# A fused attention and expert kernel: moving the gathers, the gate and the bias parts in its tail, with two buffers for stored rows

## What was changed

- VectorE: the five operations that cut the expert biases move from the end of the last attention to behind the SwiGLU statistics of batch 1. The first half of batch 0's SwiGLU moves behind the two reciprocals.
- GpSimd: the first two gathers are issued ahead of the last batch's `norm_prepare` and of `rs3_pow(1)`, the other two ahead of `z_low(1)`. `z_low(2)` moves behind the power for the gathered rows.
- TensorE: the gate's product writes to bank 5 instead of bank 7 and is issued ahead of `z_t(2)` and `ffn_down(2)`; the wait on `hz_ready` goes to the transposition of the one-hot rows, which uses bank 7. `ffn_down(1)` is no longer cut in two around `z_t(2)`.
- VectorE and ScalarE: the lists are reordered to match. The gathered rows' statistics come ahead of `swiglu_norm(2)` and `swiglu(3)`.
- `sh` and `yo` have two buffers each, taken in turn by batch (the second ones in tiles that attention no longer uses), with a semaphore for each buffer; only batches 2 and 3 wait for a store.

```diff
@@ -139,7 +139,8 @@
...
         sg, hu, hz, zn = (kf[:, 0, 512 * 0:512 * 1], kf[:, 0, 512:1024], kf[:, 1, 0:512], kf[:, 1, 512:1024])
         sg, hu, hz, zn = (a.rearrange("p (t h) -> p t h", t=T) for a in (sg, hu, hz, zn))
-        sh, yo = (kf[:, n, :].rearrange("p (t d) -> p t d", t=T) for n in (2, 3))
+        sh2 = (kf[:, 2, :].rearrange("p (t d) -> p t d", t=T), kTf[:].rearrange("p k (n d) -> p (k n) d", d=D))
+        yo2 = (kf[:, 3, :].rearrange("p (t d) -> p t d", t=T), qTf[:].rearrange("p k (n d) -> p (k n) d", d=D))

         z_full = (kf_sum[:, 0:S], kf_sum[:, S:2 * S])
@@ -209,8 +210,9 @@
...
-        x1_stored, sh_stored, out_stored, xg_in, shg_in, scattered = (
-            sem(n) for n in ("x1_stored", "sh_stored", "out_stored", "xg_in", "shg_in", "scattered"))
+        x1_stored, xg_in, shg_in, scattered = (sem(n) for n in ("x1_stored", "xg_in", "shg_in", "scattered"))
+        sh_stored = (sem("sh_stored_even"), sem("sh_stored_odd"))
+        out_stored = (sem("out_stored_even"), sem("out_stored_odd"))

         consts_ready, tanh_ready, tbo_ready, bf_consts, parts, bf3_step = (
@@ -340,11 +342,11 @@
...
             with sp.Fori(1, NB) as b:
                 store_x1(b)
-            with sp.Fori(0, NB) as b:
-                sp.wait_ge(sh_ready, 2 * b + 4)
-                sp.dma_start(s2[:, bass.ds(b * T, T), :], sh).then_inc(sh_stored, 16)
-                sp.wait_ge(yo_ready, 2 * b + 4)
-                sp.dma_start(o[:, bass.ds(b * T, T), :], yo).then_inc(out_stored, 16)
+            for b in range(NB):
+                sp.wait_ge(sh_ready, 2 * b + 2)
+                sp.dma_start(s2[:, b * T:b * T + T, :], sh2[b % 2]).then_inc(sh_stored[b % 2], 16)
+                sp.wait_ge(yo_ready, 2 * b + 2)
+                sp.dma_start(o[:, b * T:b * T + T, :], yo2[b % 2]).then_inc(out_stored[b % 2], 16)
             sp.wait_ge(scattered, 16 * MT)

@@ -539,8 +541,9 @@
...
                 pe.wait_ge(x1_ready, 2 * NB)
                 for n in pairs:
-                    pe.wait_ge(sh_ready, 2 * b + 1 + n)
-                    pe.wait_ge(yo_ready, 2 * b + 1 + n)
+                    if b:
+                        pe.wait_ge(sh_ready, 2 * b - 1 + n)
+                        pe.wait_ge(yo_ready, 2 * b - 1 + n)
                     for t in (2 * n, 2 * n + 1):
                         dst = halves(bank[2 + n])[:, t % 2, :]
@@ -564,22 +567,20 @@
...
             z_t(1)
             up_again(3)
-            ffn_down(1, (0,))
-            z_t(2)
-            ffn_down(1, (1,))
-            ffn_down(2)
+            ffn_down(1)

             pe.wait_ge(xgn_ready, 1)
...
             pe.wait_ge(xg_full, KD)
             pe.wait_ge(in_wg, 16)
-            pe.wait_ge(hz_ready, 2 * NB)
             for t in range(MT):
                 for k in range(KD):
-                    last = pe.matmul(bank[7][:, t * (E + 1):(t + 1) * (E + 1)], full[:, k, t * P:(t + 1) * P],
+                    last = pe.matmul(bank[5][:, t * (E + 1):(t + 1) * (E + 1)], full[:, k, t * P:(t + 1) * P],
                                      wg_sb[:, k, :], start=(k == 0), stop=(k == KD - 1))
             last.then_inc(pe_gate, 1)
+            z_t(2)
+            ffn_down(2)
             z_t(NB - 1)

@@ -631,6 +632,7 @@
...
                 expert_up(0, j)
             pe.wait_ge(oh3_ready, 1)
+            pe.wait_ge(hz_ready, 2 * NB)
             bank7_bf = bank[7][:].bitcast(BF16)
             for t in range(MT):
@@ -641,7 +643,7 @@
...
             expert_bias(0)
             for j in range(2, EP):
-                pe.wait_ge(yo_ready, 2 * NB + 1 + j - 2)
+                pe.wait_ge(yo_ready, 2 * NB - 1 + j - 2)
                 expert_up(0, j)
                 expert_bias(j - 1)
@@ -659,9 +661,6 @@
...
         @block.scalar
         def _(act):
-
-            act.sem_inc(sh_ready, 2)
-            act.sem_inc(sh_stored, 16)

             def weight_hi(n):
@@ -791,8 +790,9 @@
...
                 for n in pairs:
                     act.wait_ge(pe_y, 2 * b + 1 + n)
-                    act.wait_ge(sh_stored, 16 * b + 16)
-                    act.activation(sh[:, 2 * n:2 * n + 2, :], halves(bank[2 + n]), ACT.Copy).then_inc(sh_ready, 1)
+                    if b >= 2:
+                        act.wait_ge(sh_stored[b % 2], 16)
+                    act.activation(sh2[b % 2][:, 2 * n:2 * n + 2, :], halves(bank[2 + n]), ACT.Copy).then_inc(sh_ready, 1)

             act.wait_ge(tanh_ready, 1)
@@ -808,22 +808,21 @@
...
             gate_sigmoid(2, 0)
             gate_sigmoid(2, 1)
+            shared_evac(0)
             rows_hi(NB + 3)
-            shared_evac(0)
             z_evac(1)
             gate_sigmoid(3, 0)
             gate_sigmoid(3, 1)
-            shared_evac(1, (0,))
-            z_evac(2)
-            shared_evac(1, (1,))
-            shared_evac(NB - 2)
+            shared_evac(1)
             for k in range(KD):
                 act.wait_ge(pe_xgt, k + 1)
...
             for k in range(KD):
                 act.activation(xgT2[0][:, k, :], bank[k][:], ACT.Copy).then_inc(xgT_hi, 1)
+            z_evac(2)
             act.wait_ge(gate_added, 1)
             act.activation(sc[:], lg[:], ACT.Sigmoid).then_inc(sc_ready, 1)
+            shared_evac(2)
             z_evac(NB - 1)
             act.wait_ge(pe_oht, 1)
@@ -931,8 +930,6 @@
...
                 dve.tensor_copy(dst, whole).then_inc(parts, 1)

-            dve.sem_inc(yo_ready, 2)
-            dve.sem_inc(out_stored, 16)
             dve.memset(neg_half[:], -0.5).then_inc(consts_ready, 1)
             dve.memset(ones_sb[:], 1.0).then_inc(consts_ready, 1)
@@ -1090,8 +1087,6 @@
...
                 elif b == 2:
                     shared_biases()
-                else:
-                    expert_biases()

             for b in range(NB):
@@ -1139,31 +1134,29 @@
...
             def shared_out(b, pairs=(0, 1)):
                 for n in pairs:
-                    dve.wait_ge(sh_ready, 2 * b + 3 + n)
-                    dve.wait_ge(out_stored, 16 * b + 16)
-                    dve.scalar_tensor_tensor(yo[:, 2 * n:2 * n + 2, :], halves(bank[2 + n]), tanh_g[:, 1:2],
+                    dve.wait_ge(sh_ready, 2 * b + 1 + n)
+                    if b >= 2:
+                        dve.wait_ge(out_stored[b % 2], 16)
+                    dve.scalar_tensor_tensor(yo2[b % 2][:, 2 * n:2 * n + 2, :], halves(bank[2 + n]), tanh_g[:, 1:2],
                                              x1[:, bass.ds(b * T + 2 * n, 2), :], ALU.mult, ALU.add).then_inc(yo_ready, 1)

-            swiglu(0, (0,))
             for c in range(KD):
                 normalise(NB - 1, c)
             output_lo(NB - 1)
-            swiglu(0, (1,))
+            swiglu(0)
             swiglu_stats(0)
             residual(NB - 1, (bank[2], bank[3]))
...
             x1_stats(NB - 1)
             swiglu_stats(1)
+            expert_biases()
             last_rows()
             swiglu_norm(1, False)
...
             shared_out(0)
             swiglu_stats(2)
-            swiglu_norm(2, False)
-            swiglu(3)
-            shared_out(1, (0,))

             step[0] = 0
@@ -1175,21 +1168,22 @@
...
             link(dve_g, dve.tensor_scalar(veg[:], mvg[:, :, 1], LN_EPS, None, ALU.add))
             link(dve_g, dve.tensor_scalar(nmg[:], mvg[:, :, 0], -1.0, None, ALU.mult))
-            shared_out(1, (1,))
+            swiglu_norm(2, False)
             dve.wait_ge(rsg_ready, 1)
             for t in range(MT):
                 last = dve.tensor_scalar(xgn[:, t, :], xg[:, t, :], nmg[:, t:t + 1], rsg[:, t:t + 1], ALU.add, ALU.mult)
             last.then_inc(xgn_ready, 1)
-            swiglu_stats(NB - 1)
+            swiglu(3)
+            shared_out(1)
             for k in range(KD):
                 dve.wait_ge(xg_full, k + 1)
                 dve.wait_ge(xgT_hi, k + 1)
                 low(xgT2[1][:, k, :], full[:, k, :], xgT2[0][:, k, :], xgT_ready)
+            dve.wait_ge(pe_gate, 1)
+            dve.tensor_tensor(lg[:], bank[5][:, 0:MT * (E + 1)].rearrange("p (t e) -> p t e", t=MT),
+                              bc(row2(R_GB, E + 1), MT), ALU.add).then_inc(gate_added, 1)
+            swiglu_stats(NB - 1)
             swiglu_norm(NB - 1, False)
-
-            dve.wait_ge(pe_gate, 1)
-            dve.tensor_tensor(lg[:], bank[7][:, 0:MT * (E + 1)].rearrange("p (t e) -> p t e", t=MT),
-                              bc(row2(R_GB, E + 1), MT), ALU.add).then_inc(gate_added, 1)
             shared_out(NB - 2, (0,))
             step[0] = 0
@@ -1367,19 +1361,19 @@
...
             rs3_pow(0)
             z_low(0)
-            norm_prepare(NB + 3)
-            rs3_pow(1)
             pool.wait_ge(x1_stored, 16 * NB)
             pool.wait_ge(idx_ready, 1)
             gather_x1(0)
             gather_x1(1)
-            z_low(1)
+            norm_prepare(NB + 3)
+            rs3_pow(1)
             gather_x1(2)
             gather_x1(3)
+            z_low(1)
             rs3_pow(2)
-            z_low(2)
```

(8 more changed lines are left out.)

## The program it belongs to

```python
# attention: linear attention with ReLU features, 16 heads of 16, 64 features
x = x + tanh(g_xattn) * attention(layernorm(x), ctx, ctx)      # num / (den + 1e-8) per head
h = layernorm(x)                                               # rows of the feed-forward block
# shared part, on all 2048 rows, H = 128
z = layernorm(silu(h @ sw1.T + sb1) * (h @ sw2.T + sb2)) * s_ln_g + s_ln_b
shared_out = z @ sw3.T + sb3
# expert part, on the M = 512 rows that index_b, index_t name
x_moe = h[index_b, index_t]
scores = sigmoid(x_moe @ eg_w.T + eg_b); top1 = argmax(scores + exp_bias)
w = softmax([sigmoid(x_moe @ sg_w.T), scores[top1]])
y = layernorm(silu(x_moe @ ew1[top1].T + eb1) * (x_moe @ ew2[top1].T + eb2)) @ ew3[top1].T + eb3
final = shared_out.at[index_b, index_t].set(shared_out[index_b, index_t] * w[0] + y * w[1])
out = x + tanh(g_ffn) * final
```

## Baseline

| | before |
|---|---|
| median time (3 runs) | 236.34 us (236.13 to 236.37) |
| profiled execution, own time | 236.91 us |
| its span in the profile | 235.1 us |
| PE busy | 182.1 us (77%) |
| DVE (VectorE) busy | 187.0 us (80%) |
| ACT (ScalarE) busy | 110.9 us (47%) |
| POOL (GpSimd) busy | 114.2 us (49%) |
| chain that ended last | DVE 48%, PE 28%, issue 8%, ACT 5%, DMA 5%, POOL 3% |

### One profiled run, no edit

How to read it: one execution, slowest core, us unless ns; L and a number is a source line. 1 busy time by engine, 2 the same in 40 slices (tenths; PEclk the granted TensorE clock), 3 DMA queues, 4 the chain that set the end, 5 groups by cost and what they waited for, 6 DMA issues and landing times.

```text
span 235.1 us, 4708 instructions
## 1 busy us (share of the span) xinstructions
PE 182.1 (77%) x1732; PEld 139.2 (59%) x1732; DVE 187.0 (80%) x419; ACT 110.9 (47%) x215; POOL 114.2 (49%) x124
## 2 busy tenths in 40 slices
PE   0696999869996899975999159956579999985900
PEld 0584765658565786655875049945477577763700
DVE  2677699987899977999479997796966467997991
ACT  3338955475543765437365350452353654544210
POOL 1067599004960049800920463465312367877871
PEclk9999999999999799999799758999976999999785
DMA  5998202600056000420020002034341611000001
GB/s 161 310 356 305 101 3 54 262 0 3 3 177 225 0 0 0 129 96 0 17 73 0 0 0 70 22 107 162 121 149 39 214 59 43 8 0 22 0 22 45
DMA packets 14224, 19.74 MB, mean 84 GB/s; under 512 B 1257, under 2 KB 11625, under 8 KB 14209
## 3 DMA queue, kind: packets, MB, share of 16 engines
q1 hardware_dynamic: 13312, 17.86, 22.7%
q0 software_dynamic: 608, 1.58, 2.0%
q10 hardware_dynamic: 288, 0.11, 0.2%
HBM read 11.16 MB, written 6.82 MB: 76 GB/s over the span
## 4 chain that ended last, share of the span: by engine, by line
DVE 48%; PE 28%; issue 8%; ACT 5%; DMA 5%; POOL 3%; SPq 0%; DVEq 0%; ACTq 0%; POOLq 0%
DVE at L1027 11%; PE bank L355 6%; DVE ews_lo L892 5%; PE bank L356 5%; PE bank L357 5%; PE bank L410 3%; DVE qf L1042 3%; PE bank L418 2%; PE bank L422 2%; DMA ctx_sb<-in_ctx_t 2%; DVE st L898 2%; DVE vv L1051 2%; DMA scratch_sh<-kf 2%; DVE at L1030 2%; DVE ctx_lo L892 1%
## 5 line engine op out<-in xcount | busy, mean ns | idle before, releaser
L1027 DVE RECIPROCAL at<-at 128x512 f32<-128x512 f32 x8 | 26.7, 3343 | 0.0
L1310 POOL TENSOR_TENSOR xnT_lo<-full,xnT_hi 128x512 fp32r<-128x512 f32 x10 | 12.7, 1287 | 14.6 <-ACT full L676 14.6
L703 ACT ACTIVATE ctx_hi<-at 128x512 fp32r<-128x512 f32 x8 | 5.0, 631 | 28.5 <-DVE at L1030 28.5
L1323 POOL TENSOR_SCALAR ctx_hi<-ctx_sb 128x1024 fp32r<-128x1024 f32 x3 | 3.2, 1055 | 31.5 <-PE bank L410 31.5
L1291 POOL TENSOR_TENSOR rs_cur<-ve,neg_half 128x4 f32<-128x4 f32 x8 | 9.7, 1212 | 14.9 <-issue 9.4
L355 PE MATMUL bank<-wo_hi,ctx_hi 128*128 128x256 f32 x32 | 10.7, 335 | 6.6 <-DVE ctx_lo L892 6.6
L1042 DVE TENSOR_SCALAR qf<-bank,cols_sb 128x512 f32<-128x512 f32 x16 | 11.3, 746 | 5.2 <-PE bank L410 5.2
L369 PE MATMUL bank<-ident_sb,xn 128*128 128x128 f32 x64 | 10.5, 316 | 6.1 <-ACT full L676 5.1
L725 ACT ACTIVATE qf<-bank,cols_sb 128x512 f32<-128x512 f32 x16 | 10.2, 692 | 9.6 <-PE bank L410 9.6
L434 PE MATMUL bank<-qf,kvd 128*32 128x512 f32 x128 | 14.6, 595 | 0.2 <-DVE kvd L1082 0.2
L355 PE MATMUL bank<-ews_hi,kT_hi 128*128 128x512 f32 x32 | 14.0, 438 | 0.6 <-DVE kf L1144 0.6
(11 more groups left out here) (237 smaller groups left out, 650.6 us busy)
## 6 DMA issues: line engine op xcount, KB each, us to landing
ew_st<-in_ew SPq DMA_DIRECT2D x4, 768.0 KB, 4.6
scratch_x<-xs SPq DMA_DIRECT2D x4, 512.0 KB, 4.3
scratch_sh<-kf SPq DMA_DIRECT2D x4, 512.0 KB, 3.0
out<-kf SPq DMA_DIRECT2D x4, 512.0 KB, 3.0
xs<-in_x SPq DMA_DIRECT2D x1, 1536.0 KB, 11.3
ctx_sb<-in_ctx_t SPq DMA_DIRECT2D x3, 512.0 KB, 4.8
x_cur<-xs SPq DMA_DIRECT2D x3, 512.0 KB, 4.0
ctx_sb<-in_ctx_t SPq DMA_DIRECT2D x2, 256.0 KB, 5.3
```

The costliest lines, as they stand in the source:

```text
L1027: dve.reciprocal(at[:, c, :], at[:, c, :]).then_inc(rden_ready, 1)
L1310: pool.tensor_tensor(pair[1][:, m, :], full[:, m, :], pair[0][:, m, :].bitcast(F32), ALU.subtract)\
```

## Measured

New time over old: 1.0108, so slower.

| | before | after |
|---|---|---|
| median of the first comparison (4 executions each) | 236.36 us (236.13 to 237.27) | 239.32 us (237.01 to 240.28) |
| ratio, 95% interval | | 1.0108 (1.0059 to 1.0158) |
| profiled execution, own time | 236.91 us | 237.01 us |
| its span | 235.1 us | 235.2 us |
| median with attention made alike in both (last experiment, 12 each) | 235.73 us | 236.88 us |

The ratios that are given against the kernel before leave out executions that lie more than 1.5% above the fastest of the same kernel; medians and ranges are of all executions. The profiled execution is the shortest of the four, and its span is that of before, so the 3 us between the medians can't be seen in it. Further runs were needed to find where they lie.

A forecast was written before the change was run, and what follows sets the result against it. One chain from 125 us on was taken to bound the kernel: VectorE to the gathered rows, TensorE's gate, VectorE's routing, experts. Routing stayed near 177.2 us, leaving 0.8 us from the second store wait: 235.5 us, range 233.8 to 236.9.

The forecast's parts named there:

- the gate ends near 170.5 us: TensorE's gate, its gathers issued earlier and both store waits gone: starts near 167, ends near 170.5 instead of 176.15 us.
- The chain behind the gate: Between gate and routing: batch 2's transposes and eviction, GpSimd's subtraction and power, normalisation, one output step; about 6.7 us.
- where it began before: VectorE's routing would begin near 177.2 us, the same time as in the kernel before.
- The bias parts, moved: VectorE's bias operations and half a SwiGLU go behind the reciprocals: first reciprocal some 3.6 us earlier, 0.6 to 0.8 left.
- the second store wait: Wait of 2.92 us before the last `yo` evictions; two buffers remove it, 0.8 us counted as gain.
- a little later than before: When `ffn_down(3)`, on which the last output steps hang without the store wait, would come; no size given.
- the way to the other side: TensorE idles for batch 2's `z_low`, experts start later, chain behind gate 1 us longer: 237.2 us; slower had 0.18.

The follow-up runs named there:

- last experiment: 26 unused products in each of attention's last three passes, added to the kernel before and the changed kernel: 235.73 us and 236.88 us, 12 executions each.

## Review

### Why the prediction was wrong

Forecast were 235.5 us and a gain; measured were 239.32 us, and 1.15 us of loss once attention was made alike in both kernels (236.88 against 235.73 us).

The main cause of the loss is the gate's new place ahead of batch 2's transposition. The gate is done earlier, but batch 2's transposition and down projection then run behind it on TensorE, and between the two TensorE waits for ScalarE's eviction and GpSimd's subtraction. What holds the end is the experts' third product on TensorE, from whose start it is 45.2 to 45.5 us to VectorE's last instruction in all ten traces. In the first traces the gate's product ended at 170.7 us instead of 176.15 us, and from there to the third product it took 13.8 us instead of 8.3 us: a transposition of 1.0 us, 2.88 us of waiting and 3.5 us of down projection were added, 7.4 us together, and only some 1.9 us came back: 1.5 us because the experts' first two products then ran at 2.4 GHz and no longer mostly at 1.2, and 0.3 us from the store wait. On the mean of three traces of each kernel the gate's result was taken 4.7 us sooner against the end of attention, and from there to the third product it took 5.0 us longer (13.8 against 8.8 us).

With batch 2's transposition and its eviction alone put back ahead of the gate, so that their wait overlaps the gate's work, the third product came 2.5 us sooner against the end of attention (60.22 against 62.70 us). The tail (from the end of attention to VectorE's last instruction) was 105.67 us, against 108.09 to 109.01 us in three traces of the changed kernel and 107.33 to 108.61 us in three of the kernel before. The median fell from 240.68 to 236.95 us, of which the one trace of the tail explains 2.4 to 3.3 us; it still only equalled the kernel before (ratio 1.0003, 0.9968 to 1.0038), so the order without the wait is no shown gain either. About 1 us of the loss is TensorE's clock, which stood at 1.2 GHz behind the wait: with 13 unused products put into it, the third product came 1.2 us sooner (61.53 against 62.70 us) and the tail was 107.03 us, though gate to routing stayed at 7.04 us.

Point by point:

- *The gathered rows come earlier and the gate ends near 170.5 us.* Right: 170.7 us. Against the end of attention, the rows were normalised 4.7 us sooner on the mean of three traces of each kernel.
- *The chain behind the gate takes about 6.7 us, so routing begins near 177.2 us.* Right in mechanism and size: 7.04 us in all five traces with this order and nothing between, and 177.79 us. The words "where it began before" were wrong: attention in this trace happened to end 0.7 us sooner than in the one of before (121.82 against 122.53 us), and against the end of attention routing came 1.56 us later (55.97 against 54.41 us). The routing was not what held the experts, though: with the 13 unused products it began at 55.81 us, hardly sooner, and the third product still came 1.2 us sooner.
- *The bias parts, moved, leave 0.6 to 0.8 us.* The first reciprocal did start about 3.6 us earlier against the end of attention. The kernel with the bias parts put back alone took 239.46 us and its tail was 108.55 us, among the changed kernel's 108.09 to 109.01 us: no gain of that size is to be seen.
- *What is left is the second store wait, 0.8 us of its 2.92 us as gain.* This is the step that failed in the sum. The wait was real but hardly alone: in the first trace the eviction that the same step needed ended 0.31 us before the store, and in the two other traces of the kernel before VectorE waited for the eviction and not for the store. From the start of batch 3's down projection to the experts' third product it took 2.9 us in that first trace, and 2.6 us in the other two and in all of the changed kernel, so the store wait was worth 0.3 us in one trace of three. Against this stands batch 3's down projection itself, which the prediction had "a little later than before" at no stated price: behind batch 2's wait and down projection on TensorE's list it began 1.1 us later against the end of attention in the first traces (60.1 against 59.0 us), and 0.45 us later on the mean of three each. TensorE's wait for GpSimd was named in the prediction as the way to the other side, at 237.2 us, 0.9 us above the kernel before. That was the right mechanism; that its size is near the measured 1.15 us is in part luck, since it went by a chain behind the gate 1 us longer than counted, and the chain was 0.3 us longer.
- *The range, 233.8 to 236.9 us.* This is the second step that failed. Its 235.5 us are the 236.34 us of three executions less 0.8, and it gave no room for the length of attention: of the 3 us between the first medians, 1.15 us were left with attention alike. The kernel before took 234.80 to 243.62 us in 81 executions. Attention, whose code the change leaves alone, took 121.5 to 127.4 us in the eight traces without added products there, by where TensorE's granted clock fell to 1.2 GHz: the changed kernel had 121.82 us of it in an execution of 237.01 us, and 125.37 us in one of 240.87 us, with tails of 108.09 and 108.43 us. This, and not the change, is the difference between those two executions. The Trainium skill, "TensorE: Matmul & The Clock Gate", Part 1, calls the moment at which the clock rises variable from run to run; the traces agree (0.87 and 0.62 of full clock from 78 to 84 us in two traces of the changed kernel). It puts the penalty of the clock's rise below 1% of a typical kernel's span; here the clock fell and rose several times in one execution, the executions of the kernel before lay 3.6% apart in one session (235.20 to 243.62 us), and filling TensorE's idle time in attention brought that to 1.1% (234.17 to 236.70 us), so here the measurement decides.

What stays open: why the changed kernel's executions were above 240 us more often (8 of its first 14) than those of the kernel before (25 of 81, none of its first four). With attention's idle time filled, none of 12 was above 240 us in either kernel. Long executions were also rare where TensorE's wait behind the gate alone was altered: none of 12 with 13 unused products in it, and one of 11 with the transposition put back ahead of the gate, against 3 of 8 in two kernels that kept the wait (bias parts put back; idle time at 150 us filled). So the length of attention may hang on the tail in a way that no trace shows. The tail of the kernel before was 107.33, 108.61 and 108.32 us in three traces, that of the changed one 108.09, 108.43 and 109.01 us, so the traces alone would not have told 1 us of loss from none; the timed pair with attention alike does, with 0.2 to 2.0 us as its interval.

### What to carry to other kernels

Moving a step earlier on an in-order engine is only a gain if what it overtakes has slack: work out the whole list behind it up to the next thing that the end waits for, including the waits that the overtaken steps bring along. A wait that ends a chain is worth only its distance to the next-latest releaser of the same step, so look for that one before a wait's full length goes into a sum. Before a difference of 1% is explained, cut the traces at the last point that both kernels share and compare the two parts by themselves.

### What the runs showed of the hardware

26 products per pass whose results nobody uses, put into TensorE's idle time, kept its granted clock at 1.00 through attention, and in one session the median of the kernel before was 236.85 us without them (23 executions, the slowest of 243.62 us) and 235.73 us with them (12 executions, the slowest of 236.70 us). The sixteen gate products of 9 columns, with full-size weights, took 1.95 us in the two traces in which the clock stood at or near 1.00 meanwhile and 3.58 us where it stood at 0.50 throughout, on the path to the routing in every kernel.
